# Windowed attention in a six-layer transformer block: query blocks of 32 tokens, and values laid out through DRAM

## The edit

Queries are taken 32 at a time against 64 keys, so each unit has 16 score and 16 output products in place of 8 and 8. The values are projected once for each tile, copied with a column of ones beside each head, stored to DRAM by token and loaded again twice, so that each 32-query block has its 64 keys on the partitions. The products with the ones give the sums of the probabilities, so ScalarE's exponentials no longer accumulate and GpSimd no longer divides; the outputs come by token, VectorE divides them by their sums, and TensorE transposes them for the output projection. VectorE also rotates in another order: the cosine product is split in two, and the query sum is done at once, inside the same slot. Lags, rings and the order of the loads on SyncE follow. In the slot loop of TensorE the old bodies, which the listing above shows, are left out here.

```diff
...
-GQ = P // 2
-GK = GQ + WIN
-KW = WIN + P
+WINDOWS = P // WIN
+GK = 2 * WIN
+VC = 2 * (DH + 1)
 WINDOW_SLOTS = (3, 2, 3, 2, 2)
-K_LAG, QT_LAG, S_LAG, MAX_LAG, EXP_LAG, RSUM_LAG, PROBS_LAG, PT_LAG, O_LAG, OT_LAG, Y_LAG, YW_LAG = (
-    1, 2, 3, 4, 4, 5, 5, 6, 6, 7, 7, 8)
-V_RING, ROT_RING, NORM_RING, Q_RING, SCORE_RING, PROB_RING, PT_RING, O_RING = 7, 3, 5, 2, 2, 3, 2, 2
+K_LAG, V_LAG, QT_LAG, S_LAG, MAX_LAG, EXP_LAG, PT_LAG, O_LAG, NORM_LAG, OT_LAG, Y_LAG, YW_LAG = (
+    1, 1, 2, 3, 4, 4, 5, 5, 6, 6, 7, 8)
+RAW_RING, V_RING, ROT_RING, NORM_RING, Q_RING, SCORE_RING, PROB_RING, PT_RING, O_RING = 3, 4, 3, 5, 2, 2, 2, 2, 2
+STORE_TURNS = 2
...
-        QK_PS, VP_PS, QO_PS, S_PS, Y_PS, F_PS = bank[0], bank[1], bank[2], bank[3:5], bank[5], bank[6:8]
-        END_PS = (QK_PS, VP_PS, QO_PS)
+        def psum(name, banks):
+            return ctx.enter_context(nc.psum_tensor(name, [P, banks * 512], F32))
+        low = [psum(f"bank{i}", 1)[:] for i in range(3)]
+        pair = psum("bank3_4", 2)
+        high = [psum(f"bank{i}", 1)[:] for i in range(5, 8)]
+        bank = low + [pair[:, 0:512], pair[:, 512:1024]] + high
+        QK_PS, VP_PS, QT_PS, SO_PS, Y_PS, F_PS = bank[0], bank[1], bank[2], bank[3:5], bank[5][:, 0:P], bank[6:8]
+        PT_PS, OT_PS = VP_PS[:, QC:2 * QC], QT_PS[:, 0:2 * P]
+        O_AT, MAX_AT = 2 * GK, 2 * GK + VC + 2
+        both = pair[:].rearrange("p (g n) -> p g n", g=2)
+        out_ps = both[:, :, O_AT:O_AT + VC].rearrange("p g (c d) -> p g c d", c=2)
+        rowmax = pair[:, MAX_AT:MAX_AT + QH]
...
+            def store_values(u):
+                t, j = u % UL // QUADS, u % QUADS
+                done, _ = stored(u)
+                sp.wait_ge(v_kept, u + 1)
+                sp.dma_start(v_dram[j, :, WIN + t * P:WIN + (t + 1) * P, :].rearrange("g n c -> n g c"),
+                             raw[:, u % RAW_RING].rearrange("p g c d -> p g (c d)")).then_inc(done, 16)
+            def lay_values(u):
+                t, j = u % UL // QUADS, u % QUADS
+                done, _ = laid(u)
+                sp.wait_ge(*stored(u))
+                wait(sp, o_done, u - V_RING + 1)
+                for g in range(2):
+                    keys = bass.AP(tensor=v_dram.tensor, offset=(2 * j + g) * (WIN + L) * VC + t * P * VC,
+                                   ap=[[VC, GK], [WIN * VC, WINDOWS], [1, VC]])
+                    sp.dma_start(vs[GK * g:GK * (g + 1), u % V_RING].rearrange("p w c d -> p w (c d)"),
+                                 keys).then_inc(done, 16)
...
+            for u in range(UNITS):
+                store_values(u)
+                if u > 0:
+                    lay_values(u - 1)
+                l, m = u // UL + 1, u % UL
+                if l < DEPTH:
+                    if m == ATTENTION_AT:
+                        load_attention(l)
+                    if m == FEED_FORWARD_AT:
+                        load_feed_forward(l)
+                    if m == QUADS_AT and l + 1 < DEPTH:
+                        load_quads(l + 1)
+            lay_values(UNITS - 1)
...
+            def find_max(u):
+                t, r = u % UL // QUADS, u % SCORE_RING
+                dve.wait_ge(s_done, u + 1)
+                wait(dve, o_done, through(u + S_LAG, O_LAG))
+                wait(dve, exp_done, u - SCORE_RING + 1)
+                for h in range(QH):
+                    last = dve.tensor_tensor_reduce(
+                        scores[:, r, h, :], SO_PS[h % 2][:, (h // 2) * GK:(h // 2 + 1) * GK], masks[:, t, :],
+                        1.0, -3e38, ALU.add, ALU.max, rowmax[:, h:h + 1])
+                last.then_inc(max_done, 1)
+                dve.wait_ge(max_done, u + 1)
+                dve.scalar_tensor_tensor(out=nbias[:, r], in0=rowmax, scalar=-1.0, in1=rnorm[:, u % NORM_RING, 0:QH],
+                                         op0=ALU.mult, op1=ALU.mult).then_inc(nbias_done, 1)
+            def normalize_out(u):
+                r = u % O_RING
+                dve.wait_ge(o_done, u + 1)
+                dve.reciprocal(rsum[:, r], out_ps[:, :, :, DH]).then_inc(rsum_done, 1)
+                wait(dve, oT_done, u - O_RING + 1)
+                dve.wait_ge(rsum_done, u + 1)
+                dve.tensor_tensor(o_sb[:, r].rearrange("p c g d -> p g c d"), out_ps[:, :, :, 0:DH],
+                                  rsum[:, r, :, :, None].broadcast_to([P, 2, 2, DH]), ALU.mult).then_inc(norm_done, 1)
+            def rotate(u):
+                l, t, j = parts(u)
+                r = u % ROT_RING
+                tab = tables[:, l % 2, t]
+                heads = QK_PS.rearrange("p (s h d) -> p s h d", s=2, h=QH)
+                cos_sin = rot[:, r].rearrange("p c (s h) d -> p c s h d", s=2)
+                dve.wait_ge(square_done, u + 1)
+                if t == 0:
+                    dve.wait_ge(tables_set, (l + 1) * TILES)
+                wait(dve, qkT_done, u - ROT_RING + 1)
+                for a in range(2):
+                    here, there = slice(a * HALF, (a + 1) * HALF), slice((1 - a) * HALF, (2 - a) * HALF)
+                    last = dve.tensor_tensor(cos_sin[:, 1, :, :, there], heads[:, :, :, here],
+                                             tab[:, :, 1, None, here].broadcast_to([P, 2, QH, HALF]), ALU.mult)
+                last.then_inc(sin_done, 1)
+                dve.tensor_tensor(cos_sin[:, 0, 1], heads[:, 1],
+                                  tab[:, 1, 0, None, :].broadcast_to([P, QH, DH]), ALU.mult).then_inc(rot_done, 1)
+                dve.wait_ge(sin_done, u + 1)
+                dve.tensor_tensor(heads[:, 0], heads[:, 0],
+                                  tab[:, 0, 0, None, :].broadcast_to([P, QH, DH]), ALU.mult).then_inc(qcos_done, 1)
+                dve.wait_ge(qcos_done, u + 1)
+                dve.tensor_tensor(cos_sin[:, 0, 0], heads[:, 0], cos_sin[:, 1, 0], ALU.add).then_inc(qsum_done, 1)
+            def sum_squares(u):
+                dve.wait_ge(square_done, u + 1)
+                dve.tensor_reduce(sumsq[:, u % ROT_RING, 0, :], square[:], AX.X, ALU.add).then_inc(ssq_done, 1)
+                dve.wait_ge(ssq_done, u + 1)
+                dve.tensor_scalar(sumsq[:, u % ROT_RING, 1, :], sumsq[:, u % ROT_RING, 0, :], 1e-24, None,
+                                  ALU.max).then_inc(floor_done, 1)
...
-            def divide_probs(n):
-                if (u := unit(n, PROBS_LAG)) is not None:
-                    r = u % PROB_RING
-                    pool.wait_ge(rsum_done, u + 1)
-                    pool.tensor_tensor(probs[:, r], probs[:, r], rsum[:, r, :, None].broadcast_to([P, QH, GK]),
-                                       ALU.mult).then_inc(probs_done, 1)
...
+            def keep_v(u):
+                act.wait_ge(v_done, u + 1)
+                if u >= RAW_RING:
+                    act.wait_ge(*stored(u - RAW_RING))
+                act.activation(raw[:, u % RAW_RING, :, :, 0:DH].rearrange("p g c d -> p c g d"),
+                               VP_PS[:, 0:QC].rearrange("p (c g d) -> p c g d", c=2, g=2), ACT.Copy).then_inc(v_kept, 1)
+            def keep_oT(u):
+                act.wait_ge(oT_done, u + 1)
+                act.activation(oT[:, u % O_RING, :], OT_PS, ACT.Copy).then_inc(o_kept, 1)
+            def keep_pT(u):
+                act.wait_ge(pT_done, u + 1)
+                act.activation(pT[:, u % PT_RING].rearrange("p c n -> p (c n)"), PT_PS, ACT.Copy).then_inc(pT_kept, 1)
+            def keep_qk(u):
+                l, t, j = parts(u)
+                qkT = QT_PS.rearrange("p (c k) -> p c k", c=4)
+                act.wait_ge(qkT_done, u + 1)
+                act.activation(q_sb[:, u % Q_RING], qkT[:, 0:2], ACT.Copy)
+                act.activation(k_sb[:, j, :, WIN + t * P:WIN + (t + 1) * P], qkT[:, 2:4], ACT.Copy).then_inc(qk_kept, 1)
+            def take_squares(u):
+                act.wait_ge(proj_done, u + 1)
+                wait(act, ssq_done, u)
+                act.activation(square[:].rearrange("p h d -> p (h d)"), QK_PS, ACT.Square).then_inc(square_done, 1)
+            def exponentials(u):
+                act.wait_ge(nbias_done, u + 1)
+                wait(act, pT_done, u - PROB_RING + 1)
+                for h in range(QH):
+                    last = act.activation(probs[:, u % PROB_RING, h, :], scores[:, u % SCORE_RING, h, :], ACT.Exp,
+                                          bias=nbias[:, u % SCORE_RING, h:h + 1],
+                                          scale=rnorm[:, u % NORM_RING, h:h + 1])
+                last.then_inc(exp_done, 1)
...
+            def project_v(u, n):
+                l, t, j = parts(u)
+                wait(pe, pT_kept, through(n, PT_LAG))
+                wait(pe, v_kept, u)
+                split_product(VP_PS[:, 0:QC], u // QUADS, l, j, slice(2, 3)).then_inc(v_done, 1)
+            def transpose_probs(u, n):
+                pe.wait_ge(exp_done, u + 1)
+                wait(pe, v_kept, through(n - 1, V_LAG))
+                wait(pe, pT_kept, u)
+                for c in range(2):
```

(158 more changed lines are left out.)

192 lines of the change are left out of this document (58 added, 134 removed).

## The program it belongs to

```python
# q, k, v = split(shift_tokens(x) @ Wqkv); q, k normalized over the head, scaled, rotated
bk2, bv2 = look(bk), look(bv)          # each 32-token window sees itself and the one before
mask = (it < jb) | (it > jb + w) | (jb == -1)
sim = einsum('bhwie,bhwje->bhwij', bq, bk2) * 8.0
attn = softmax(where(mask, -max, sim), -1)
out = einsum('bhwij,bhwje->bhwie', attn, bv2)
x = out @ Wo + x
```

## Baseline

| | |
|---|---|
| time, median of 3 runs | 709.97 us (709.67 to 711.19) |
| profiled execution, span of the slowest core | 712.7 us (cores 700.4 to 712.7) |
| TensorE busy | 631.9 us (89%) |
| VectorE busy | 618.7 us (87%) |
| ScalarE busy | 577.0 us (81%) |
| GpSimd busy | 535.3 us (75%) |
| DMA packets | 31446, 19.82 MB |

### Profiler output for the unedited kernel

How to read it: one execution, slowest core, us unless ns; L and a number is a source line. 1 busy time by engine, 2 the same in 40 slices (tenths; PEclk the granted TensorE clock), 3 DMA queues, 4 the chain that set the end, 5 groups by cost and what they waited for, 6 DMA issues and landing times. The chain is left out here.

```text
span 712.7 us, 19638 instructions; the slowest of 8 cores (700.4 to 712.7 us)
## 1 busy us (share of the span) xinstructions
PE 631.9 (89%) x6948; PEld 525.9 (74%) x6948; DVE 618.7 (87%) x2538; ACT 577.0 (81%) x1761; POOL 535.3 (75%) x593
## 2 busy tenths in 40 slices
PE   5568999999999999889989889989889989899984
PEld 5346788888777778677878777878677878778863
DVE  3687999888999988899988999998999998989845
ACT  1336788888988979888979888989888989999981
POOL 1457898688779878779878779878779877779621
PEclk9756888888999999999999999999999999999995
DMA  6520200100121100111100111100110000000000
GB/s 179 155 56 2 53 24 1 46 1 2 34 45 33 46 2 2 34 32 46 46 2 2 35 31 47 41 7 3 35 31 3 1 3 1 3 1 2 3 1 19
DMA packets 31446, 19.82 MB, mean 28 GB/s; under 512 B 10358, under 2 KB 30452, under 8 KB 31348
## 3 DMA queue, kind: packets, MB, share of 16 engines
q1 hardware_dynamic: 31348, 18.56, 9.6%
HBM read 18.23 MB, written 0.33 MB: 26 GB/s over the span
## 5 line engine op out<-in xcount | busy, mean ns | idle before, releaser
L947 PE MATMUL bank<-wqkv_hi,xw 128*128 128x512 f32 x720 | 228.0, 359 | 48.9 <-DVE rot_memory L651 43.3
L876 ACT ACTIVATE probs<-scores,nbias,rnorm 128x96 f32<-128x96 f32 x480 | 218.2, 464 | 4.4 <-DVE nbias L603 4.0
L734 POOL TENSOR_TENSOR rnorm<-sumsq,half_neg 128x8 f32<-128x8 f32 x120 | 202.0, 1684 | 0.0
L947 PEld LDWEIGHTS bank<-wqkv_hi,xw 128*128 128x128 f32 x720 | 123.6, 179 | 82.2 <-issue 38.3
L712 POOL TENSOR_TENSOR probs<-probs,rsum 128x384 f32<-128x384 f32 x120 | 100.2, 835 | 97.3 <-DVE rsum L566 96.8
L827 ACT ACTIVATE square<-bank 128x512 f32<-128x512 f32 x120 | 71.5, 596 | 72.2 <-PE bank L947 71.6
L947 PE MATMUL bank<-wqkv_lo,xw 128*128 128x512 f32 x360 | 118.8, 330 | 0.0
L725 POOL TENSOR_TENSOR rot_memory<-rot_memory 128x256 f32<-128x256 f32 x120 | 91.1, 759 | 11.7 <-DVE rot_memory L651 11.7
L561 DVE TENSOR_REDUCE sumsq<-square 128x8 f32<-128x512 f32 x120 | 81.9, 683 | 16.2 <-ACT square L827 14.5
L876 ACT ACTIVATION_READ_ACCUMULATOR probs<-scores,nbias,rnorm 128x1 f32 x480 | 94.4, 197 | 0.0
L583 DVE CUSTOM_DVE_ANT_0 scores<-bank,masks 128x96 f32<-128x96 f32 x480 | 91.3, 244 | 0.7 <-PE bank L1062 0.7
(11 more groups left out here) (107 smaller groups left out, 1232.7 us busy)
## 6 DMA issues: line engine op xcount, KB each, us to landing
wqkv<-in_Wqkv SPq DMA_DIRECT2D x24, 384.0 KB, 4.1
wo<-in_Wo SPq DMA_DIRECT2D x6, 512.0 KB, 4.0
w<-in_W SPq DMA_DIRECT2D x6, 341.0 KB
w<-in_W SPq DMA_DIRECT2D x6, 128.0 KB
rotary_sb<-in_rotary SPq DMA_DIRECT2D x1, 640.0 KB, 5.8
resid<-in_x SPq DMA_DIRECT2D x2, 256.0 KB, 4.6
fcols<-in_b SPq DMA_DIRECT2D x30, 0.5 KB
out_x<-xn SPq DMA_DIRECT2D x2, 128.0 KB, 2.0
```

The lines of the kernel that those rows point to most:

```text
L734: pool.tensor_tensor(rnorm[:, u % NORM_RING, :], sumsq[:, r, 1, :], half_neg[:, 0:2 * QH], ALU.pow).then_inc(rnorm_done, 1)
L876: last = act.activation(probs[:, u % PROB_RING, h, :], scores[:, u % SCORE_RING, h, :], ACT.Exp, bias=nbias[:, u % SCORE_RING, h:h + 1], s ...
L947: last = pe.matmul(dst, xw[:, g % 2, part, window], w[:, l % 2, j, columns].rearrange("p a n -> p (a n)"), start=(i == 0), stop=(i == 2))
```

## Forecast, written ahead of the run

No engine bound alone before; VectorE was to become the limit at about 5.0 us per unit. With shorter waits a unit takes about 5.2 us, 0.06 less, 7 us over 120 units: 703 us, 8 in 10 between 670 and 748.

## Measured

The edit cost 2.7% of the run time.

The kernel became slower: 729.78 us, median of 4 runs (726.77 to 731.64), against 710.1 us before. The ratio is 1.027, with a 95% interval of 1.0242 to 1.0297, so about 19 us were lost. Two kernels in the experiments had one execution each in which the cores of one die ran at a granted clock of about 0.84 and the time was some 2% longer; it is left out of their medians.

The account below looks back on a forecast made before the run.

Parts of the forecast that it names:

- the dividing product: On VectorE, in place of the copy of the outputs (0.24 us per unit): a product of the same shape, about 0.41 us each.
- VectorE would rise by some 0.2 us per unit: VectorE's work per unit was to rise from 4.79 to about 5.0 us and become the limit.
- With shorter waits a unit takes about 5.2 us: In the whole unit, shorter waits were to bring 5.26 us to about 5.2, 0.06 less, 7 us over 120 units.
- The split rotation: On VectorE, splitting the cosine product and waiting for each step was to add an estimated 0.15 us per unit.
- The shorter maxima: On VectorE, the shorter row maxima were to return about as much as the split rotation added, 0.15 us.
- the way through DRAM stays off the path: The values' store and reload through DRAM had four units to finish and should not lengthen the run.
- TensorE was to stay at 4.9 us per unit: On TensorE, 0.4 us saved on the value product, small matmuls at 1.66 us against 1.26; total near 4.9 us.
- The feared price of the doubled small products: On TensorE, score and output matmuls stay at 36 to 43 ns per record, so doubling their count makes 2.5 us.
- ScalarE was to lose over 1 us per unit: On ScalarE, accumulator reads vanish and exponential rows shorten: over 1 us freed, so the squares start sooner.
- the way in which the kernel was thought to become slower, through TensorE: Strongest rival: TensorE reaches 5.7 us per unit and the kernel about 765 us; chance of slower overall 0.43.

## Afterwards

### Why the prediction was wrong

The main cause: the change moved work onto VectorE, which became the fullest engine, and the relief of the other three bought back little. VectorE's busy time rose from 618.7 to 637.8 us, and the kernel's time from 710.1 to 729.8. With the dividing product cut to 64 of its 256 columns and no semaphore moved (three quarters of the outputs are then left out), VectorE was busy for 615.8 us and the kernel took 716.1, 0.6% above the kernel before. With the row maxima kept in SBUF as well, VectorE was busy for 601.0 us and the kernel took 703.4, 1% below it. A shorter instruction also releases the next engine sooner, and no run separates that from the work saved.

That VectorE would rise by some 0.2 us per unit (a unit is one tile and four heads, 120 in all) and become the limit was forecast, and it rose by 0.16. What failed is the step behind it: "With shorter waits a unit takes about 5.2 us", 0.06 less than before. For that the time in which VectorE isn't busy had to shrink by more than its work grew, by about 0.26 us per unit. It went from 94.0 us (span 712.7) to 87.1 (span 724.9), 0.06 us per unit, or 0.04 as the mean over the eight cores. So the added work on an engine that was busy 91 of 100 us in the middle of the run lengthened the run; the 79.8 us freed on ScalarE and the 104.4 on GpSimd bought back only a small part. In the last layer, where no weights are rounded, VectorE's work grew by 8.2 us and the layer by 7.

The terms of VectorE's sum: the dividing product came out as forecast, 0.425 us against an estimated 0.41. The split rotation was to add 0.15 us with its waits, and its products added 0.10. The shorter maxima were to return about 0.15 us per unit and returned nothing, 91.8 us against 91.3 for 480: the change also put their results in PSUM, whose accumulator reads last 139 ns against 80. With the results in SBUF alone the kernel took 723.4 us. The Trainium skill, on the page Perfetto Trace Analysis under Optimizing Scalar/DVE Operations, gives VectorE about 60 ns of overhead for an access to SBUF and about 125 ns to PSUM, as busy time of the engine, a profiled duration being about twice that. The trace agrees in direction; in size the profiled reads differ by 59 ns and the starts of successive maxima by about 40, both less than the 65 between those figures.

That the sum came so near is partly luck. The missing return of the maxima was made up by instructions that the change didn't touch and the forecast didn't count: the lower bound on the sums of squares went from 250 to 192 ns on average and the rounding of the weights from 413 to 325, together 0.11 us per unit. Their medians hardly moved (165 to 172 ns and 285 to 285), so before the change more of them had been drawn out, the longest to 796 and 839 ns. Both read and write SBUF alone, and GpSimd's busy time fell by 104.4 us at the same time; whether that is the reason no run tests.

That the way through DRAM stays off the path was wrong by a third of the loss: with values laid out for the first 4 units only, the kernel took 722.7 us, 7.1 less. How the trip costs it isn't settled. TensorE's waits in front of the output products, for which the trace of the changed kernel names no releaser, were 5.0 us and are gone without the trip; VectorE's for the outputs behind them were 8.5, and 5.9 without it. Of TensorE's waits in the changed kernel (us, times, longest):

```profile
PE bank L1115 <- issue: 5.0, 4, 2.4
```

TensorE was to stay at 4.9 us per unit and instead fell, 631.9 to 569.4 us over the run. The feared price of the doubled small products never came: 15 and 19 ns per record against 36 and 43 before. So the way in which the kernel was thought to become slower, through TensorE, was the wrong one too; it became slower while TensorE had 17 of 100 us to spare. Its granted clock fell as well, from 0.954 to 0.935 of full speed as the mean over the cores, but that is unlikely to have cost much: in one execution with the old rotation put back, the cores of one die ran at 0.84 to 0.87 and those of the other at 0.92 to 0.93, and they took 721.9 and 720.2 us on average. The Trainium skill says on the page TensorEngine Tiling (Array Packing), under PSUM Bottleneck, that tiling speeds up TensorE but not the evacuation of PSUM, which may become the bottleneck. The trace agrees in part: TensorE fell from 92 to 83 of 100 us and VectorE stood at 93, but it had stood at 91 before, and its work had grown.

ScalarE was to lose over 1 us per unit and lost 0.66. The accumulator reads of the exponentials are gone, so that one exponential starts about 0.33 us after the other where it was 0.45; the copies of probabilities and values fell from 70.4 to about 45.5 us each, but ScalarE now makes all 120 copies of the outputs, 46.1 us against 19.4 for 52.

VectorE's busy time is not the whole of it. When the division was given to GpSimd through a copy on ScalarE, VectorE's work fell by 35.4 us and the kernel took 744.2 us, because its maxima then waited 67.0 us, 25.6 of them for that copy by the trace. And with the old rotation put back the kernel took 724.4 us with VectorE nearly as busy as in the changed kernel, 636.5 us; whether the 5 us come from the earlier freed bank or from fewer waits for a step's own result is open.

### What to carry to other kernels

Where three engines stand near 90%, price a change by what it adds to the one that will be fullest, and count the relief of the others as nothing unless that engine's waits, or the length of its own instructions, are shown to hang on them. To relieve the full engine, shrink its instructions in place: work handed to another engine can come back as a longer wait in front of the next instruction, if both meet in one buffer. A small result beside a large one, like a row maximum, belongs where its write is cheap: here the write set the pace of the maxima.

### What the runs showed of the hardware

- A maximum over 64 columns with its accumulator read into PSUM starts every 0.18 us on VectorE, as one over 96 columns with the read into SBUF did; over 64 columns into SBUF it is every 0.14 us. The reads last 139 ns into PSUM and 80 or 81 into SBUF.
- Products of 64 rows by 32 columns of weights take 15 ns of TensorE's busy time per record with 64 columns moved and 19 with 65, their weight loads running inside that time. Those of 64 by 64 with 96 columns had taken 36, and those of 96 by 64 with 64 columns 43.
- ScalarE's exponential with a bias and a scale per partition lasts 443 ns on 64 columns and 464 on 96, so 32 columns make a difference of 21 ns. One starts about 0.33 us after the other, and 0.45 us where an accumulator read follows each.
- With unchanged work, the mean length of some of VectorE's instructions from SBUF to SBUF differed between two kernels, 250 and 192 ns or 413 and 325, while two that read PSUM kept theirs (a product into X 485 and 484 ns, a sum into Y 296 and 296). Why is open.
